# Edge tiles gathered once, with masked adds into two buckets, and edge lists built beside the first layer

## The edit

Each edge tile is gathered once: the step lists are the tiles themselves, 782 in the first graph layer and 518 in each later one. The one-hot goes by the destination's lane (its number within a bucket), four consecutive tiles accumulate in one PSUM bank, and each bank is added twice under a mask by lane: lanes at or above the lane of the group's first destination go to that bucket, the lanes below it go to the next. Data that this does not fit sets a flag, `apart`, and takes the old lists in a branch (`general_lists`). The order test, the lists (by 21 transposes instead of the matmuls of `prepare`) and the dense part of the first layer become one block, `prologue`; moments, lists and tests are VectorE work interleaved with the tiles of the dense part. The expert stage loses the tests that move there. The last batch of a layer has two node tiles instead of one.

```diff
+G = 4
+EG = -(-ET // G)
+HOTS, LEAD = 8, 6
-S0 = TD + F - 1
-SG = STEPS - S0
+GT = ET - TD
+GG = -(-GT // G)
-DENSE_END = 785
+DENSE_END = 738
-    return sorted(out, key=lambda a: a[2]) + [(NT - 1, 1, STEPS)]
+    return sorted(out, key=lambda a: a[2]) + [(NT - 2, 2, ET + 2)]
...
-            order_edges(nc, ins, dram, c, sb, pb, sem)
-            prepare(nc, ins, dram, c, sb, pb, sem)
-            first_layer(nc, ins, dram, c, sb, pb, sem)
+            prologue(nc, ins, dram, c, sb, pb, sem)
+            apart = nc.values_load(c["apart"][0:1, 0:1], min_val=0, max_val=1,
...
+            with nc.If(apart > 0):
+                general_lists(nc, ins, dram, c, sb, pb)
...
+def prologue(nc, ins, dram, c, sb, pb, sem):
...
+        @block.tensor
+        def _(pe):
...
+            for lst, banks in ((dst_f, pN), (src_f, pT), (w_t, pO)):
+                for k in range(EC):
+                    mm = pe.transpose(banks[k // 4][:, k % 4 * P:(k % 4 + 1) * P], lst[:, k, :], c["ident"][:, :])
+                mm.then_inc(s_turn, 1)
...
+            turn(0)
+            pe.wait_ge(s_w, 48)
+            for t in range(NT):
+                if t + 1 < NT:
+                    turn(t + 1)
+                pe.wait_ge(s_xt, t + 1)
...
+                for n, bank in enumerate((pN[t % 2], pO[t % 2])):
+                    for k in range(KD):
+                        mm = pe.matmul(bank[:, 0:D], xt[:, t % 4, k * P:(k + 1) * P], w[:, k, n * D:(n + 1) * D],
+                                       start=(k == 0), stop=(k == KD - 1))
+                mm.then_inc(s_M, 1)
...
+        @block.vector
+        def _(v):
...
+            for t in range(NT):
+                own(t)
+                if t + TG < NT:
+                    normalised(t + TG)
+                if t % TG == 0 and t // TG + 2 < NG:
+                    moments(t // TG + 2)
+                if t % TG == TG - 1 and t // TG + 2 < NG:
+                    inverse(t // TG + 2)
+                strand(t)
...
+def run_tensor(r, pe, psum, between):
+
+    for k in range(ET):
+        if k % 2 == 0:
+            pe.wait_ge(r["s_scaled"], min(k + 2, ET))
+            pe.wait_ge(r["s_hot"], min(k + 2, ET))
+        if k % G == 0 and k >= OH * G:
+            pe.wait_ge(r["s_add"], 2 * (k // G - OH + 1))
+        pe.matmul(psum[k // G % OH][:, 0:AW], r["hots"][:, k % HOTS, :], r["rows"][:, k % R, 0:AW],
+                  start=(k % G == 0), stop=(k % G == G - 1 or k == ET - 1)).then_inc(r["s_mm"], 1)
...
+def add_group(c, v, bank, g, off, width):
+
     acc = c["ACC"][:, :, :].rearrange("p t d -> p (t d)")
...
+    for k, lanes in enumerate((acc[:, 0:NT * AW], acc[:, AW:(NT + 1) * AW])):
+        a = lanes[:, bass.ds(off, width)]
+        v.scalar_tensor_tensor(out=a, in0=bank[:, 0:width], scalar=c["mask"][:, k, g:g + 1], in1=a,
+                               op0=ALU.mult, op1=ALU.add).then_inc(c["ring"]["s_add"], 1)
...
@@ -2102,15 +2186,16 @@
 
             for l in range(1, LAYERS + 1):
                 dense(l, 0, AHEAD_MM)
-                for i in range(SG):
-                    n, s, x = (l - 1) * SG + i, S0 + i, i % RG
+                for i in range(GT):
+                    n, s, x = ET + (l - 1) * GT + i, TD + i, i % RG
...
-                    pe.matmul(pS[i % OH][:, 0:D], d["hot"][:, i % OH, :], d["rows"][:, x, :],
-                              start=True, stop=True).then_inc(r["s_mm"], 1)
+                    pe.matmul(pS[i // G % OH][:, 0:D], d["hot"][:, i % HOTS, :], d["rows"][:, x, :],
+                              start=(i % G == 0), stop=(i % G == G - 1 or i == GT - 1)).then_inc(r["s_mm"], 1)
                     dense(l, AHEAD_MM if i == 0 else quota(s - 1), quota(s))
```

More of the change, by code:

```diff
@@ L77 @@
 AHEAD_MM = 40
[L78 to L79 removed]
+DENSE_END = 738
+SLACK = 12
+LANES, DOUBTS = 6, 15
 def quota(s):
@@ L85, in quota @@
         return MM
-    return min(MM, AHEAD_MM + -(-(s - S0 + 1) * (MM - AHEAD_MM) // (DENSE_END - S0)))
+    return min(MM, AHEAD_MM + -(-(s - TD + 1) * (MM - AHEAD_MM) // (DENSE_END - TD)))
 def bucket_done(i):
-    return min(s for s in range(S0, STEPS) if quota(s) >= NT * (i + 1))
+    return min(s for s in range(TD, ET) if quota(s) >= NT * (i + 1))
 def batches():
-    out = [(F + 2 * k, 2, T0 + 34 * k) for k in range((NT - 1 - F) // 2)]
-    if (NT - 1 - F) % 2:
-        out.append((NT - 2, 1, T0 + 34 * len(out) - 17))
+    out = [(t, 2, 16 * (t + 2) + SLACK) for t in range(F, NT - 2, 2)]
     taken = [s for _, _, s in out]
@@ L104, in batches, with landed @@
         out.append((t, n, s))
-    return sorted(out, key=lambda a: a[2]) + [(NT - 1, 1, STEPS)]
+    return sorted(out, key=lambda a: a[2]) + [(NT - 2, 2, ET + 2)]
 GROUPS = batches()
 FIRST = [sum(n for _, n, _ in GROUPS[:k]) for k in range(len(GROUPS) + 1)]
-LATEST = [s for t, n, s in GROUPS if t >= F and s < STEPS]
-NEEDS = [t + n for t, n, s in GROUPS if t >= F and s < STEPS]
 def group_of(t):
     return next(k for k, (a, n, _) in enumerate(GROUPS) if a <= t < a + n)
+def landed(k, tiles, ring, x):
+    return sum(1 for i in range(min(tiles, k // Q * Q + Q)) if i % ring // Q == x)
 def build(nc, ins, out, dram):
@@ L154, in build @@
             convolutions(nc, ins, dram, c, moe, sb, pb, sem)
-        c["X"] = c["ACC"][:, :, 0:D]
+        c["X"] = c["ACC"][:, 0:NT, 0:D]
         slices(nc, ins, out, c, sb, pb, sem)
-def order_edges(nc, ins, dram, c, sb, pb, sem):
-    full = P - 1
-    rest = E - full * EF
+def prologue(nc, ins, dram, c, sb, pb, sem):
     with ExitStack() as ctx:
-        dst_i = sb("dst_o", [P, EF + 1], I32, ctx)
-        dst_f = sb("dstf_o", [P, EF + 1], F32, ctx)
-        falls = sb("falls", [P, EF], F32, ctx)
[L171 to L253, removed]
@@ L256, in sort_edges @@
-def sort_edges(nc, ins, dram, t, rows, sem):
+        w = sb("w_both", [P, KD, 2 * D], F32, ctx)
+        bias = sb("bias_a", [P, D], F32, ctx)
+        xn = sb("xn_a", [P, 2 * TG, D], F32, ctx)
+        xt = sb("xt_a", [P, 4, D], F32, ctx)
+        h = sb("h_a", [P, 2 * TG, D], F32, ctx)
+        zero = sb("zero_a", [P, D], F32, ctx)
+        stat = sb("stat_a", [P, TG, 6], F32, ctx)
+        sd = sb("sd_a", [P, NT], F32, ctx)
+        src_t = sb("src_t", [P, EC, P], I32, ctx)
+        dst_t = sb("dst_t", [P, EC, P], I32, ctx)
@@ new lines, in prologue @@
+        w_t = sb("w_t", [P, EC, P], F32, ctx)
+        src_f = sb("src_f", [P, EC, P], F32, ctx)
+        dst_f = sb("dst_f", [P, EC, P], F32, ctx)
+        dcol = sb("dcol", [P, EC * P], F32, ctx)
+        lane_i = sb("lane_i_a", [P, 2, ET], I32, ctx)
+        now_i = sb("now_i", [P, EF], I32, ctx)
+        next_i = sb("next_i", [P, EF], I32, ctx)
+        falls = sb("falls", [P, EF], F32, ctx)
+        deg_i = sb("deg_i", [P, 2, TD], I32, ctx)
+        same = sb("same", [P, TD], F32, ctx)
+        head = sb("head", [P, EG], F32, ctx)
@@ new lines, in prologue @@
+        head_i = sb("head_i", [P, 3, EG], I32, ctx)
+        head_f = sb("head_f", [P, 2, EG], F32, ctx)
+        wide = sb("wide", [P, EG - 1], F32, ctx)
+        NL, NH = NB - LAG, (NT - 2 - F) // 2
+        need = sb("need", [P, NL + NH], F32, ctx)
+        part = sb("part", [P, 1], F32, ctx)
+        firsts = sb("firsts", [P, P], F32, ctx)
+        ones = sb("ones_a", [P, P], F32, ctx)
+        bad = sb("bad", [P, 7], F32, ctx)
+        bads = sb("bads", [P, 1], F32, ctx)
+        pT = [pb(f"pT_a{k}", ctx) for k in range(2)]
@@ new lines, in prologue @@
+        pN = [pb(f"pN_a{k}", ctx) for k in range(2)]
+        pO = [pb(f"pO_a{k}", ctx) for k in range(2)]
+        pH, pB = pb("pH_a", ctx), pb("pB_a", ctx)
+        s_const, s_clear, s_tiles, s_flat, s_w = sem("n_const"), sem("n_clear"), sem("n_tiles"), sem("n_flat"), sem("n_w")
+        s_x = [sem(f"n_x{k}") for k in range(3)]
+        s_cast, s_turn, s_kept, s_took, s_head, s_chain = (sem("n_cast"), sem("n_turn"), sem("n_kept"), sem("n_took"),
+                                                          sem("n_head"), sem("n_chain"))
@@ new lines, in prologue @@
+        s_mv, s_sd, s_rs, s_xn, s_T, s_xt, s_M, s_h, s_own, s_tab = (sem("n_mv"), sem("n_sd"), sem("n_rs"), sem("n_xn"), sem("n_T"),
+                                                                    sem("n_xt"), sem("n_M"), sem("n_h"), sem("n_own"), sem("n_tab"))
+        X_OF = (0, 1, 1, 2, 2, 2, 2)
+        X_WAIT = (16, 32, 32, 80, 80, 80, 80)
+        full = (EC - 1) * P * P
+        rows = (E - full) // P
+        rest = E - full - rows * P
+        HALF_T = 4 * P
+        block = ctx.enter_context(nc.Block())
@@ new lines, in _, with tiles, flat @@
+        @block.sync
+        def _(sp):
+            def tiles(a, t):
+                sp.dma_start(t[:, 0:EC - 1, :], a[0:full].rearrange("(c p e) -> p c e", p=P, e=P)).then_inc(s_tiles, 16)
+                sp.dma_start(t[0:rows, EC - 1, :], a[full:full + rows * P].rearrange("(p e) -> p e", e=P)).then_inc(s_tiles, 16)
```

(237 more changed lines are left out.)

478 lines of the change are left out of this document (227 added, 251 removed).

## The program it belongs to

```python
edge_index = jnp.stack([src, dst])
x = x + L0_gnn(layernorm(x), src, dst, edge_weight)   # segment_sum(w * (x @ w_nbr)[src], dst) + x @ w_own + bias
x = x + L0_ffn(layernorm(x))                          # top-2 of 8 experts, 256 -> 1024 -> 256, gelu
x = x + L1_gnn(layernorm(x), edge_index)              # 3 times: segment_sum(norm * (x @ W)[src], dst) + b,
                                                      #   layernorm, relu; self loops, norm by degrees
x = x + L1_ffn(layernorm(x))                          # slice attention, 8 heads, 64 slices
```

## Baseline

| | |
|---|---|
| time, median of 3 runs | 4816.04 us (4811.76 to 4816.72) |
| the profiled execution's own time | 4825.84 us |
| its span in the profile | 4824.1 us |
| TensorE busy | 4012.5 us (83%) |
| GpSimd busy | 3025.0 us (63%) |
| VectorE busy | 2543.1 us (53%) |
| ScalarE busy | 889.2 us (18%) |
| first gather of the first graph layer | at 207.4 us |
| last gather of the first graph layer | at 1252.7 us |
| gathers of the three later layers | 2301.4 to 4427.3 us |

### One profiled run, no edit

How to read it: one execution, slowest core, us unless ns; L and a number is a source line. 1 busy time by engine, 2 the same in 40 slices (tenths; PEclk the granted TensorE clock), 3 DMA queues, 4 the chain that set the end, 5 groups by cost and what they waited for, 6 DMA issues and landing times. The chain is left out here.

```text
span 4824.1 us, 60237 instructions
## 1 busy us (share of the span) xinstructions
PE 4012.5 (83%) x17174; PEld 3274.8 (68%) x17174; DVE 2543.1 (53%) x8335; ACT 889.2 (18%) x2164; POOL 3025.0 (63%) x2997
## 2 busy tenths in 40 slices
PE   5756665655689999995899997999997999995988
PEld 3634444444478888884788886888886877774657
DVE  4455555555721111116466666566665666666873
ACT  0233333333112222224010001000001000000322
POOL 0277777777348778870677776777776777775000
PEclk9977777777799999997999999999999999998998
DMA  2345555555256667668766666666666666663001
GB/s 90 90 160 165 161 164 165 161 165 163 69 175 190 184 191 196 183 164 270 224 200 199 197 193 197 204 193 196 195 195 199 206 193 194 198 192 87 0 11 54
DMA packets 431961, 800.20 MB, mean 166 GB/s; under 512 B 111293, under 2 KB 268388, under 8 KB 431652
## 3 DMA queue, kind: packets, MB, share of 16 engines
q1 hardware_dynamic: 256536, 433.94, 27.7%
q0 software_dynamic: 168288, 356.06, 26.6%
q10 hardware_dynamic: 6876, 7.21, 0.5%
HBM read 676.15 MB, written 115.59 MB: 164 GB/s over the span
## 5 line engine op out<-in xcount | busy, mean ns | idle before, releaser
L2058 POOL DMA_INDIRECT rows_h<-table,step_src x1656 | 1590.1, 960 | 665.9 <-issue 601.0
L2098 PE MATMUL bank_g<-X,piece_h 128*128 128x256 f32 x4998 | 1332.4, 380 | 14.5 <-DMA piece_h<-edges_A 14.5
L2112 PE MATMUL bank_g<-rows_h,hot_h 128*128 128x256 f32 x3312 | 1009.5, 392 | 140.4 <-DMA rows_h<-table,step_src 126.9
L2259 DVE TENSOR_TENSOR ACC<-bank_g,ACC 128x256 f32 x1656 | 701.9, 424 | 758.5 <-PE bank_g L2112 749.7
L676 POOL DMA_INDIRECT rows_r<-table,step_src x832 | 792.9, 953 | 427.4 <-issue 407.3
L2098 PEld LDWEIGHTS bank_g<-X,piece_h 128*128 128x128 f32 x4998 | 954.3, 191 | 146.1 <-issue 14.9
L703 PE MATMUL bank_r<-rows_r,hot_r 128*128 128x257 f32 x1664 | 601.1, 522 | 426.0 <-ACT rows_r L686 406.9
L2112 PEld LDWEIGHTS bank_g<-rows_h,hot_h 128*128 128x128 f32 x3312 | 622.0, 194 | 292.3 <-DMA rows_h<-table,step_src 192.7
L703 PEld LDWEIGHTS bank_r<-rows_r,hot_r 128*128 128x128 f32 x1664 | 413.4, 262 | 594.3 <-ACT rows_r L686 511.0
L728 DVE TENSOR_TENSOR ACC<-bank_r,ACC 128x257 f32 x832 | 353.0, 424 | 450.5 <-PE bank_r L703 440.6
L2155 DVE TENSOR_SCALAR hot_h<-lane,step_dst 128x128 f32<-128x128 f32 x1656 | 491.5, 297 | 20.0 <-issue 20.0
(11 more groups left out here) (322 smaller groups left out, 3110.7 us busy)
## 6 DMA issues: line engine op xcount, KB each, us to landing
piece_h<-edges_A SPq DMA_DIRECT2D x357, 448.0 KB, 3.6
w_e<-in_L_ffn_W SPq DMA_DIRECT2D x112, 1024.0 KB, 8.3
edges_A<-zero_r SPq DMA_DIRECT2D x119, 448.0 KB
rows_h<-table,step_src POOLq DMA_INDIRECT x1656
rows_r<-table,step_src POOLq DMA_INDIRECT x832, 2.8
got_c<-y SPq DMA_DIRECT2D x14, 896.0 KB, 9.2
table<-ACC SPq DMA_DIRECT2D x46, 256.0 KB
X<-table SPq DMA_DIRECT2D x12, 896.0 KB, 12.4
```

Source lines behind the costliest of these rows:

```text
L2058: nc.gpsimd.indirect_dma_start(out=d["rows"][:, x, :], out_offset=None, in_=tables[l - 1][:, :], in_offset=bass.IndirectOffsetOnAxis(ap=c[ ...
L2098: mm = pe.matmul(pD[o % 2][:, 0:D], d["piece"][:, n % AB, x % PC, :], c["X"][:, ORDER[x // PC] * PC + x % PC, :], start=(x == 0), stop=(x ...
L2112: pe.matmul(pS[i % OH][:, 0:D], d["hot"][:, i % OH, :], d["rows"][:, x, :], start=True, stop=True).then_inc(r["s_mm"], 1)
L2259: v.tensor_tensor(a, pS[i % OH][:, 0:D], a, ALU.add).then_inc(r["s_add"], 1)
```

## On the chip

Run time went down by 4.6%.

| | before | after |
|---|---|---|
| time, median of 4 runs | 4814.20 us | 4593.45 us (4590.32 to 4596.34) |
| ratio | | 0.9539, 95% interval 0.9528 to 0.9550 |
| span of the profiled execution | 4824.1 us | 4594.6 us |

A forecast was written before the change was run, and what follows sets the result against it. TensorE was taken to bound the first layer's tiles, GpSimd the first graph layer's gathers, and both engines to be near their limit in the later layers; 4816 - 55 - 63 - 95 + 10 = 4613 us, range 4545 to 4690.

The forecast's parts named there:

- the term ahead of the first gather: Stretch before the first gather, about 207 us: merging order test, lists and first layer brings the first gather about 55 us earlier.
- The first graph layer, 63 us forecast: First graph layer's gathers: GpSimd sets the pace, 1.26 us a gather is kept, fifty gathers fewer give 63 us.
- The reason given for GpSimd's idle time: First graph layer: about 300 ns idle per gather, close to the one-hots' time on VectorE, whose number per gather stays.
- the slow case of 4940 us: Masked adds hold up GpSimd's issue: 0.14 us more on each of 2336 gathers costs 327 us; slower given 0.04.
- The later layers, 95 us forecast: Later layers, GpSimd and TensorE both near their limit: 102 gathers fewer, counted as 95 us.
- the 36 us cut: Later layers: 131 us if GpSimd alone limited, counted as 95 because TensorE loses only 102 matmuls and no dense ones.
- The total wait of TensorE for rows, 118.4 us: Later layers: TensorE waits for rows only 118.4 us in all, mostly behind the dense work at each layer's end.
- The start of the tiles: First layer's tiles in the merged block: start estimated at 40 us, where they had started near 100 us.
- mostly fit VectorE's idle half: First layer's tiles: VectorE is busy 20.6 of 40 us, so moments, lists and tests mostly fit its idle time.
- The 10 us given back: Longer last batch, branch and grouped adds at layer ends: cost about 10 us.

## Review

### Why the prediction was right, and where two terms were not

The forecast was 4613 us with a range of 4545 to 4690; the measured time is 4593.45 us, 221 us faster where 203 were forecast. The main cause is the one forecast: the change issues 152 gathers fewer (50 in the first graph layer, 34 in each of the three later ones), and GpSimd, which needs about 1.25 us for each, sets the pace of these four stages. With 152 gathers put back into a tile that nobody reads, and all else left as in the changed kernel, the time went back up to 4785 us, 188 us of the 221. That the sum came within 18 us owes something to luck: the term ahead of the first gather was forecast 26.5 us too large and that of the later layers 33 us too small.

**The first graph layer, 63 us forecast, 65.2 measured.** Right in size: 832 gathers took 1045.3 us and 782 take 980.1, 1.26 and 1.25 us each.

**The reason given for GpSimd's idle time was wrong.** The prediction saw 300 ns of idle per gather beside 311 ns of one-hot on VectorE, took one for the cause of the other, and kept the pitch because the number of one-hots per gather stays. The gap is 0.30 us before any one-hot is built, and 0.30 us between the scatters of the expert stage, which builds none. It goes with GpSimd's own issue of an indirect DMA. The sum was not touched, since the pitch stays by either reason; but the slow case of 4940 us, masked adds that hold up GpSimd, rested on it, and a gather of the first graph layer still takes 1.25 us with the masked adds beside it. The Trainium skill, GPSIMD Engine Reference, section Key points, says that GpSimd shares its SBUF interfaces with VectorE and that some VectorE instructions contend with it; this trace shows no such cost in the gap before a gather, 0.30 us with VectorE nearly idle (7.7 us of 60) and with VectorE busy 245 us of 400.

**The later layers, 95 us forecast, 128.0 measured: this is the largest term that was mis-sized.** The step that failed reads that 131 us would come "if GpSimd were the only limit, but TensorE loses only 102 of its matmuls and no dense ones", so that 36 us were cut off. The premise was sound, the size was not. In the changed kernel the gathers keep 1.26 us while TensorE is busy 399.5 to 400.0 us of 400 in the first two of these layers (378.1 in the third): it just carries the pace that GpSimd sets, and GpSimd's price is paid in full. The gathers give 133.7 us where that price was 131; 5.7 us of it go again at the two turns between the layers, where GpSimd waits for the next table 38.6 us instead of 32.9. With the 102 matmuls and VectorE's old number of adds put back, and the gathers left out, these layers took 15.8 us more. So with the gathers left out the old load of these two engines costs 16 us, and the load that the change leaves costs nothing in the pace of the gathers; the 36 us cut had no row behind it. The total wait of TensorE for rows, 118.4 us, did not tell this, and it was misread: it does not lie "mostly" behind the dense work at each layer's end. Of the 126.9 us over the whole of these layers in the kernel before, 65.6 lie in the last 70 us or so of each layer and 46 in the rest of the third. So it says neither how full TensorE is in between nor how much room is left there. A window of 400 us in the middle of the second layer does: 387.4 us busy before, 399.5 after.

**Ahead of the first gather, 55 us forecast, 28.5 measured.** The start of the tiles was estimated at 40 us and is 46.4, against 97.9 before: 51.5 us won. Then 20 us are given back, since the 49 tiles take 123 us and not 103; and 3 us more go between the last tile and the first gather, 9.3 us after and 6.5 before. The step that failed is that the moments, lists and tests "mostly fit VectorE's idle half". They fit by amount, but seven tiles' moments come in one block of 3 us; ScalarE comes to the root of these moments and waits for them 3.8 to 4.2 us, the copy of the tile that TensorE needs next stands behind that root, and TensorE stands still for 2.5 to 3.1 us, five times, and then runs its next products at half speed. That path is read from the trace: in the pause that ends at 94.8 us the banks that TensorE needs had been empty since 90.5 us. With the same moments taken one tile at a time, and the root five tiles later, the tiles took 109 us and the whole kernel some 13 us less; which of the two did it was not separated. The rest of the 20 us is mainly one more pause, in which the test of the edges' order waits for its lists; that was read from the trace and not tried. In two other profiled executions with the same first block the tiles took 118 and 120 us and the first gather came at 173.9 and 176.1 us, so 5 us of this term are not settled.

**The 6 us of late start.** The trace points to ScalarE's order of work, twice. First, VectorE has the first moments at 22.9 us, and ScalarE takes their root only once it has issued the last of the loads of the node features.

```profile
30.03 8.52 ACTq L279 DMA_DIRECT2D X<-in_x  x1
38.59 1.28 ACT L283 ACT_TABLE_LOAD   x1 [38.59 <-issue]
39.88 0.30 ACT L283 ACTIVATE sd_a<-mv,eps 128x7 f32<-128x7 f32 x1
...
45.73 0.30 ACT L283 ACTIVATE sd_a<-mv,eps 128x7 f32<-128x7 f32 x1 [3.92 <-DVE mv L367]
45.94 0.64 ACT L299 ACTIVATE xt_a<-pT_a 128x256 f32<-128x256 f32 x2
...
46.36 2.08 PE L342 MATMUL pN_a<-w_both,xt_a 128*128 128x256 f32 x4 [3.37 <-ACT xt_a L299]
```

Second, the first copy for TensorE stands behind the root of the second group's moments, as in the pauses above: TensorE waits 3.37 us for it. That the loads issued from another queue, or that root issued later, would bring the start forward was not tried.

**The 10 us given back by the longer last batch, the branch and the grouped adds** are there in size, inside the other stretches: 5.7 us at the two turns between the later layers, and 2.8 us between the last tile of the first block and the first gather, where the branch now stands. Which of the three causes each was not separated. The rest behind the last gather is 0.3 us longer. The stretch of the experts, forecast as unchanged, is 8.1 us shorter, spread over its parts by 1 to 3 us each; why was not tried.

### What to carry to other kernels

Where one engine issues transfers at a fixed pitch, the time of the stage is their number times that pitch, and taking some of them out pays in full as long as the other engines still fit into the pitch; read that from a window in the middle of the stage that holds no turn between layers, not from a sum of waits over all of it. Put the removed item back alone, and the rest of the old load back alone: the pair tells which of the two paid, and how much room is left. Work that fits an engine's idle half by amount may still cost when it comes in one block: look for the engine that waits for the block in its own order of work, and for what stands behind that wait.

### What was not expected of the hardware

The idle time between two indirect DMAs of GpSimd is 0.30 us whatever the transfer: ahead of gathers of 0.95 us and of scatters of 1.57 us, with VectorE nearly idle or busy. After a pause of 2.54 us TensorE's next two products took 2.00 and 1.88 us where they take 1.03 in steady state. The granted clock of that stretch was 0.54, close to the lower of TensorE's two levels (1.2 and 2.4 GHz), and that of the stretch behind it 1.00:

```profile
94.80:98.50 3.70, 3.68 (x10) 2.86 (x11) 0.45 (x2) 0.51 (x2) 0.00 (x0) 0.54 0.00 0
98.50:104.00 5.50, 5.50 (x30) 4.81 (x29) 3.59 (x10) 1.98 (x6) 0.00 (x0) 1.00 0.02 3
```

So this pause cost another 1.8 us behind it.
